# Graph network and expert mixture: the padded copy of x replaced by a gather by node numbers

**Trace summary.** One profiled execution on the slowest core, in us unless ns is written; L12 is line 12 of the kernel. 1 busy time (PEld: TensorE's weight loads), 2 busy tenths in 40 slices (PEclk: granted clock), 3 DMA queues, 4 the chain that ended last, 5 costly groups with the idle time before them and its releaser, 6 DMA issues. The chain is left out here.

```text
span 3362.0 us, 55541 instructions
## 1 busy us (share of the span) xinstructions
PE 3113.0 (93%) x18917; PEld 1986.4 (59%) x18917; DVE 1903.1 (57%) x3069; ACT 1148.4 (34%) x1357; POOL 1896.1 (56%) x1804
## 2 busy tenths in 40 slices
PE   1669999999999999879999999999999998689998
PEld 1346767676767676545666666666666653345665
DVE  4974444444444444357787777777777772101332
ACT  3742232223322222225444444444444441111000
POOL 3357777777777777277666666666666631100000
PEclk9889999999999999999999999999999999899999
DMA  7689999999999999399999889988988979999996
GB/s 281 234 294 365 326 330 323 332 320 335 321 339 320 335 322 332 126 333 365 312 306 308 308 309 311 311 307 306 306 311 308 309 249 344 309 339 260 269 275 167
DMA packets 341258, 1021.87 MB, mean 304 GB/s; under 512 B 146808, under 2 KB 150162, under 8 KB 332016
## 3 DMA queue, kind: packets, MB, share of 16 engines
q0 software_dynamic: 137376, 664.09, 56.9%
q1 hardware_dynamic: 185768, 303.65, 27.8%
q10 hardware_dynamic: 17848, 50.60, 4.5%
HBM read 876.65 MB, written 135.08 MB: 301 GB/s over the span
## 5 line engine op out<-in xcount | busy, mean ns | idle before, releaser
L1458 POOL DMA_INDIRECT xs<-table,idx x833 | 879.1, 1055 | 484.2 <-PE m_part L1635 278.1
L977 POOL DMA_INDIRECT xs<-table,idx x833 | 922.8, 1108 | 299.8 <-issue 189.9
L1635 PE MATMUL m_part<-xs 128*128 128x512 f16 (+1 forms) x3332 | 587.2, 328 | 29.4 <-DMA xs<-table,idx 23.3
L1232 PE MATMUL a_part<-xs 128*128 128x512 f16 (+1 forms) x3332 | 584.2, 329 | 28.9 <-DMA xs<-table,idx 18.3
L1212 PE MATMUL a_ps_o<-Ws,xs 128*128 128x512 f16 x3528 | 590.8, 326 | 3.4 <-ACT xs L1044 2.0
L1635 PEld LDWEIGHTS m_part<-xs 128*128 128x128 f16 x3332 | 418.3, 142 | 168.1 <-issue 49.2
L1232 PEld LDWEIGHTS a_part<-xs 128*128 128x128 f16 x3332 | 414.5, 142 | 158.9 <-issue 41.2
L1212 PEld LDWEIGHTS a_ps_o<-Ws,xs 128*128 128x128 f16 x3528 | 345.5, 98 | 228.8 <-issue 3.5
L1664 PE MATMUL m_ps_l<-xs,m_xT 128*128 128x512 f16 x1764 | 388.7, 379 | 0.2
L1651 PE MATMUL m_ps_s<-dw_mem,xn_mem 128*128 128x512 f16 x1296 | 312.0, 380 | 3.1 <-DVE xs L1525 3.0
L1664 PEld LDWEIGHTS m_ps_l<-xs,m_xT 128*128 128x128 f16 x1764 | 172.2, 98 | 207.5 <-issue 1.5
(11 more groups left out here) (407 smaller groups left out, 3679.5 us busy)
## 6 DMA issues: line engine op xcount, KB each, us to landing
xs<-in_L_ffn_w_dram SPq DMA_DIRECT2D x64, 1152.0 KB, 10.7
xs<-table SPq DMA_DIRECT2D x98, 384.0 KB, 6.2
xs<-table,idx POOLq DMA_INDIRECT x1666, 5.5
cw_dram<-xs SPq DMA_DIRECT2D x49, 512.0 KB, 5.9
table<-arena SPq DMA_DIRECT2D x49, 384.0 KB, 2.7
table<-xs SPq DMA_DIRECT2D x49, 384.0 KB, 4.6
xs<-x_pad SPq DMA_DIRECT2D x49, 384.0 KB, 5.8
x_dram<-xs SPq DMA_DIRECT2D x49, 384.0 KB, 5.9
```

What stands on the lines that cost most here:

```text
L977: pool.indirect_dma_start(out=ring[:, t, :], out_offset=None, in_=table, in_offset=bass.IndirectOffsetOnAxis(ap=idx[:, k:k + 1], axis=0)). ...
L1232: mm = nc.tensor.matmul(part[:, bass.ds(to + a, z - a)], pick[:, i % 2, :, t], ring[:, n % RING, half * D + a:half * D + z], start=False, ...
L1458: pool.indirect_dma_start(out=ring[:, t, :], out_offset=None, in_=table, in_offset=bass.IndirectOffsetOnAxis(ap=idx[:, n:n + 1], axis=0)). ...
L1635: mm = nc.tensor.matmul(part[:, bass.ds(off + at, e - f)], pick[:, i % 2, :, t], ring[:, n % RING, half * D + f:half * D + e], start=False ...
```

**Old kernel.**

- median of 3 runs: 3364.0 us (3360.77 to 3366.35)
- profiled execution: 3363.81 us, span 3362.0 us
- PE / DVE / ACT / POOL busy: 93% / 57% / 34% / 56%
- mean granted clock of TensorE: 0.975
- DMA: 1021.87 MB, mean 304 GB/s
- indirect gathers on POOL: 833 a layer, 1108 ns each in the first, 1055 ns in the second

**Reference program.**

```python
def gcn_conv(x, W, b, src, dst, n_nodes):
    h = x @ W
    deg = jax.ops.segment_sum(jnp.ones_like(dst, dtype=h.dtype), dst, num_segments=n_nodes)
    dinv = jnp.where(deg > 0, jax.lax.rsqrt(deg), 0.0)
    norm = dinv[src] * dinv[dst]
    msgs = h[src] * norm[:, None]
    out = jax.ops.segment_sum(msgs, dst, num_segments=n_nodes)
    return out + b
...
x = x + gcn(relu(gcn(layernorm(x))))           # self loops included
x = x + soft_mixture(layernorm(x))             # 32 experts, 32 slots each
```

**Patch.** The copies into x_pad are gone. The first layer makes, once, the node numbers of every bin's block: the block numbers come from the table's packed word (VectorE), one matmul with ones spreads them over the partitions, and VectorE makes 128 * block + partition, at most N - 1. The second layer loads a bin's rows of x by an indirect DMA of GpSimd with these numbers, issued behind the bin's 13th row gather, in place of SyncE's load. GpSimd waits there for what SyncE waited for.

```diff
@@ -100,7 +100,6 @@
     tab_dram = nc.dram_tensor("tab_dram", (QC * P, 4), I32).ap()
     table1 = nc.dram_tensor("table1", (NBR * P, 2 * D), F16).ap()
-    x_pad = nc.dram_tensor("x_pad", (NBR * P, D), F32).ap()
     table2 = nc.dram_tensor("table2", (NBR * P, 2 * D), F16).ap()
     x2_dram = nc.dram_tensor("x2_dram", (NBR * P, D), F32).ap()
@@ -122,6 +121,7 @@
         lnf = sb("lnf", [P, NBR], F32)
         lnb = sb("lnb", [P, NBR], F32)
+        own_rows = lnb[:, :].bitcast(I32)
         xs = sb("xs", [P, NBR * D], F32)
         slots, phi_mem, misc_mem, rows_mem, sums_mem = pieces(xs, (DC * K, DC * K, 4 * D, CT * D, G * HC * D))
@@ -150,12 +150,12 @@
             dw_mem = mid.enter_context(nc.sbuf_tensor("dw_mem", [P, DW * 2 * K], F16))
-            second_layer(nc, table2, idx, dloc, tab, dinv_g, brow2, valid, phi_h, phi_l, scl, slots, ident16, iota_x,
-                         x_pad, x2_dram, cw_dram, rows_mem, sums_mem, misc_mem, w1, w2, w1_first, w1_second, w2_place, w1_in, w2_in,
+            second_layer(nc, table2, own_rows, idx, dloc, tab, dinv_g, brow2, valid, phi_h, phi_l, scl, slots, ident16, iota_x,
+                         x, x2_dram, cw_dram, rows_mem, sums_mem, misc_mem, w1, w2, w1_first, w1_second, w2_place, w1_in, w2_in,
@@ -892,6 +892,11 @@
         assert HIGH_AT + DC + 1 < NBR
         zeros = sb("zeros", [P, 1], F32)
+        part_no = sb("part_no", [P, 1], F32)
+        block_i = sb("block_i", [1, NBR], I32)
+        block_f = sb("block_f", [1, NBR], F32)
+        own_f = sb("own_f", [P, NBR], F32)
+        OWN_AT = 20
         ones32 = sb("ones32", [P, P], F32)
         f1 = sb("f1", [P, 1], F32)
@@ -918,7 +923,10 @@
         ps_o = ctx.enter_context(nc.psum_tensor("a_ps_o", [P, 1024], F32))
         gathered = [sem(f"gathered{t}") for t in range(RING)]
-        x_copied = sem("x_copied")
+        in_block = sem("in_block")
+        block_r = sem("block_r")
+        own_of = sem("own_of")
+        own_read = sem("own_read")
         self_in = [sem(f"self{s}") for s in range(2)]
         stored = [sem(f"stored{s}") for s in range(2)]
@@ -947,11 +955,6 @@
                         wait(sp, based, 2 * (i - 1))
                         sp.dma_start(own[:, i % 2, :], table[bass.ds(b * P, P), :]).then_inc(self_in[i % 2], 16)
-                    if i < NBR - 1:
-                        sp.dma_start(x_pad[i * P:(i + 1) * P, :], x[i * P:(i + 1) * P, :]).then_inc(x_copied, 16)
-                    if i == NBR - 1:
-                        sp.dma_start(x_pad[i * P:N, :], x[i * P:N, :]).then_inc(x_copied, 16)
-                        sp.dma_start(x_pad[N:NBR * P, :], x[0:NBR * P - N, :]).then_inc(x_copied, 16)
                     if i == 0:
                         sp.dma_start(brow[:, :], b1.rearrange("(o d) -> o d", o=1).to_broadcast([P, D])).then_inc(b_in, 16)
@@ -965,12 +968,12 @@
                         sp.wait_ge(t_lo, j + 1)
                         sp.dma_start(table2[bass.ds(b * P, P), :], stage[:, j % 2, :]).then_inc(stored[j % 2], 16)
-                sp.wait_ge(x_copied, 16 * (NBR + 1))
                 sp.wait_ge(stored[0], 16 * ((NBR + 1) // 2))
                 sp.wait_ge(stored[1], 16 * (NBR // 2))
 
             @block.gpsimd
             def _(pool):
+                pool.iota(part_no[:, :], [[1, 1]], base=0, channel_multiplier=1, allow_small_or_imprecise_dtypes=True).then_inc(in_block, 1)
                 for k in range(NT):
                     t = k % RING
@@ -1099,6 +1102,17 @@
                     v.nop().then_inc(bound_r, 1)
 
+                def own_blocks():
+                    link(v.tensor_scalar(block_i[:, :], tab[:, :].rearrange("o (b c) -> o b c", c=4)[:, :, 1], 63, None, ALU.bitwise_and))
+                    v.tensor_copy(block_f[:, :], block_i[:, :]).then_inc(block_r, 1)
+
+                def own_places():
+                    v.wait_ge(in_block, 1)
+                    v.wait_ge(own_of, 1)
+                    v.tensor_scalar(own_f[:, :], ps_o[:, 896:896 + NBR], float(P), part_no[:, 0:1], ALU.mult, ALU.add).then_inc(own_read, 1)
+                    v.wait_ge(own_read, 1)
+                    v.tensor_scalar(own_rows[:, :], own_f[:, :], float(N - 1), None, ALU.min)
+
                 def out_scales():
                     v.wait_ge(bound_s, 1)
@@ -1169,6 +1183,8 @@
                         if i == 1:
                             out_scales()
+                        if i == OWN_AT - 2:
+                            own_blocks()
                     j = i - 2
                     if j >= 0:
@@ -1194,6 +1210,8 @@
                                 v.scalar_tensor_tensor(W2s[1][:, c, :], Wf2[:, c * D:(c + 1) * D], sc2[:, 0:1], W2s[0][:, c, :],
                                                        ALU.mult, ALU.subtract).then_inc(lo2, 1)
+                        if i == OWN_AT - 1:
+                            own_places()
                         v.wait_ge(prod1, i + 1)
                         wait(v, h_lo, i)
@@ -1287,6 +1305,10 @@
                             pe.wait_ge(lo1, DC)
                             pe.wait_ge(bound_r, 1)
+                        if i == OWN_AT:
+                            pe.wait_ge(block_r, 1)
+                            nc.tensor.matmul(ps_o[:, 896:896 + NBR], ones32[0:1, :], block_f[:, :], start=True, stop=True).then_inc(own_of, 1)
+                            pe.wait_ge(own_read, 1)
                         product(vT, W1s).then_inc(prod1, 1)
                     steps(10, CT)
@@ -1323,6 +1345,7 @@
 
         RING = ROWS_RING
+        X_AT = 12
         UNITS = 2 * DC
         PER = UNITS // GB
@@ -1421,10 +1444,6 @@
                         sp.wait_ge(x2_r, j + 1)
                         sp.dma_start(x2_dram[bass.ds(b2 * P, P), :], xb[:, j % 2, :]).then_inc(x2_out[j % 2], 16)
-                    if i < NBR:
-                        wait(sp, xn_f, i - 1)
-                        wait(sp, x2_out[i % 2], 16 * (i // 2))
-                        sp.dma_start(xb[:, i % 2, :], x_pad[bass.ds(b * P, P), :]).then_inc(x_in[i % 2], 16)
                     k = i - 3
                     if k == NBR - 2:
@@ -1457,6 +1476,12 @@
                     pool.indirect_dma_start(out=ring[:, t, :], out_offset=None, in_=table,
                                             in_offset=bass.IndirectOffsetOnAxis(ap=idx[:, n:n + 1], axis=0)).then_inc(gathered[t], 16)
+                    i, t = divmod(n, CT)
+                    if t == X_AT:
+                        wait(pool, xn_f, i - 1)
+                        wait(pool, x2_out[i % 2], 16 * (i // 2))
+                        pool.indirect_dma_start(out=xb[:, i % 2, :], out_offset=None, in_=x,
+                                                in_offset=bass.IndirectOffsetOnAxis(ap=own_rows[:, i:i + 1], axis=0)).then_inc(x_in[i % 2], 16)
 
             @block.scalar
```

More of the change, by code:

```diff
@@ L152, in gnn_ffn @@
                 out2 = sbc("out2", [P, 1], F32)
-                first_layer(nc, x, x_pad, table1, table2, w_in, b1, b2, phi, scale, Ws, brow1, brow2, inv1, out2, idx, dloc, tab, dinv, dinv_as, dinv_s2,
+                first_layer(nc, table1, table2, own_rows, w_in, b1, b2, phi, scale, Ws, brow1, brow2, inv1, out2, idx, dloc, tab, dinv, dinv_as, dinv_s2,
                             dinv_g, phi_h, phi_l, scl, slots, phi_mem, ident16, iota_x, rows_mem, sums_mem, misc_mem)
@@ L855, in pieces, with first_layer @@
         at += n
-def first_layer(nc, x, x_pad, table, table2, w_in, b1, b2, phi, scale, Ws, brow, brow2, inv, out2, idx, dloc, tab, dinv, dinv_as, dinv_s2,
+def first_layer(nc, table, table2, own_rows, w_in, b1, b2, phi, scale, Ws, brow, brow2, inv, out2, idx, dloc, tab, dinv, dinv_as, dinv_s2,
                 dinv_g, phi_h, phi_l, scl, phi_f, phi_mem, ident16, iota_x, rows_mem, sums_mem, misc_mem):
@@ L1309, in spread, with second_layer @@
     return rows.rearrange("p (d c) -> p c d", c=n)
-def second_layer(nc, table, idx, dloc, tab, dinv_g, brow, valid, phi_h, phi_l, scl, slots, ident16, iota_x, x_pad, x2_dram, cw_dram,
+def second_layer(nc, table, own_rows, idx, dloc, tab, dinv_g, brow, valid, phi_h, phi_l, scl, slots, ident16, iota_x, x, x2_dram, cw_dram,
                  rows_mem, sums_mem, misc_mem, w1, w2, w1_first, w1_second, w2_place, w1_in, w2_in, xn_mem, dw_mem):
```

**Predicted.** The prediction took TensorE to set the time in both graph layers. From 3364.0 us it took 2 for the copies, added 1 for the second layer's start and 0.7 for the stall: 3363.7 us, no measurable change, between 3357 and 3368.

**Outcome.** About level: a run takes 0.19% more time than it did.

The change made the kernel slower by 0.19%: 3370.8 us against 3364.0 us, medians of 41 and 42 runs, ratio 1.0019 with a 95% interval of 1.0013 to 1.0025 (4 to 8 us). The profiled execution took 3371.36 us. Of the 41 runs of the changed kernel two were slow (3913.5 and 9984.4 us, at granted clocks of 0.811 and 0.308); the ratio leaves them out, and the other 39 have a median of 3370.7 us. Single executions of one kernel scatter by about 4 us (standard deviation), so a trace alone can't carry a difference of this size; the repeated runs do, and the traces say where.

A forecast was written before the change was run, and what follows sets the result against it.

The forecast's parts named there:

- The extra 1.36 us fits: Second layer's bins: 18 gathers take 24.4 of 26.7 us, so one more gather fits; only the layer's start loses 1 us.
- The stall for the node numbers: First layer, where node numbers are made: one PE stall of about 0.7 us, from a VectorE operation and its handing over.
- The copies: First layer: removing 50 copies into x_pad gains 2 us at the start, where PE awaits first gathers, nothing in steady part.
- The rival: Second layer: DMA backs up GpSimd's queue, each x gather starves PE 1.36 us, 49 times, 67 us; chance of slower 0.10.

**Why the prediction was wrong.**

**The main cause.** The kernel lost 6.7 us (0.19%) because the extra gather of x sits in GpSimd's queue during the first six bins of the second layer, and GpSimd paces those bins. There it is never idle for more than 0.31 us between two gathers. It needs 23.2 us for the 17 gathers of a bin (139.5 us for six bins), and bins 1 to 4 took 23.3 to 24.7 us before. TensorE has room there. A steady bin of 27.27 us has 36 products for the mixture's slots, 8.7 us at the 312.0 us for 1296 in the page of before, and bins 1 to 4 have none, so I estimate 18.6 us of work for it. Its records show it busy for 21.2 of 23 us there (1505 to 1528 us), so its room is 2 to 5 us a bin and not known better. Each gather of x adds 1.25 us to GpSimd, six of them 7.5 us, and GpSimd's six bins grew from 139.5 to 147.0 us. All kernels side by side; GpSimd's first six bins run from the start of the layer's first row gather to that of the 103rd, and an iota is a small GpSimd instruction that starts no DMA:

| kernel | GpSimd, its first six bins | first layer's last sum to bin 8 | repeated runs, against before |
|---|---|---|---|
| before | 139.5 us | 275.2 us | |
| the change: x gathered in all 49 bins | 147.0 | 281.1 | +6.7 us |
| x gathered in the first six bins alone, SyncE loads the rest | 148.6 | 281.7 | +9.8 |
| SyncE loads the first six, x gathered in the other 43 | 138.7 | 272.4 | +2.3 |
| before, with six small gathers (4 KB each) | 146.7 | 279.9 | +4.9 |
| before, with 24 iotas in each of the six bins | 147.7 | 279.2 | +8.1 |
| before, with eight iotas in each | 138.9 | 273.5 | +3.4 |
| before, without the copies | 139.1 | 273.4 | -2.2 |

In the traces the stretch follows GpSimd's time: 272.4 to 275.2 us where its six bins took 138.7 to 139.5, and 279.2 to 281.7 where they took 146.7 to 148.6. It is so with 384 KB a gather, with 4 KB and with no transfer at all, so it is GpSimd's time and not the traffic. Two ends are open. The kernel with eight iotas was 3.4 us slower in the repeated runs (0.3 to 6.7), which its trace, the fastest of its 12 executions, doesn't show. And why some gathers hold GpSimd for 1.4 to 1.9 us instead of 0.95 no run shows; traffic may have a part in that. The Trainium skill bears on how to read a gather's row ("Perfetto Trace Analysis", section "DMA Instruction — SWDGE (GPSIMD)"): the profiled end of a DMA issued by GpSimd is when its cores have written the last descriptor, not when the data have moved. The trace agrees: most gathers take 0.95 us on POOL and land 5.0 us after their issue (the median), and a small one took 0.96 us on POOL too.

**"The extra 1.36 us fits", with 1 us lost at the layer's start: this is the step that failed.** The first half was right: 40 steady bins took 1090.87 us before and 1090.83 after. The second half took the start for one event, the tiles behind the first gather of x. It is a stretch of six bins in which GpSimd has no time to spare, so each bin pays anew. The prediction had divided the time from the first to the last load of x by 48 and so got a mean bin of 26.7 us, against which its 24.4 us for 18 gathers had room. The mean hid four bins of 23.3 to 24.7 us (and one of 29.0) behind 43 of 27.27, and in those four there was next to none. The term was put at 1 us; the trace pair has 5.9 us. In the repeated runs the changed kernel and the one with SyncE loading the first six bins differ by 4.8 us (3370.8 and 3365.9), and the kernel with only these six gathers lies 7.5 us above the latter (3373.4).

**The stall for the node numbers, put at 0.7 us**, was 1.5 us: bin 19 to 20 of the first layer took 25.61 instead of 24.10 us, in every kernel that made the numbers. PE waited 1.0 us of it for VectorE, and the small matmul took 0.42 us, which the estimate had left out. The mechanism was right, and the size was put at half. The iota ahead of the first gather took 0.13 us.

**The copies, put at 2 us of gain**, all of it at the start of the first layer, and nothing in the steady bins: right as far as it can be seen. Left out alone they gave 2.2 us by the medians, with an interval from 6 us faster to 1 us slower, and the steady bins stayed at 24.10 us. 38 MB less traffic bought next to nothing, since TensorE waited 0.8 us in all for gathered rows from 250 to 1420 us.

**The rival**, a GpSimd without slack that starves TensorE in all 49 bins and costs 67 us, had the consequence right and the extent wrong: six bins, not 49. Its reason, DMA that backs up GpSimd's queue, is not shown; the 1.25 us of a gather are enough.

Together: 1.5 us for the stall and 4.8 to 7.5 for the gathers, less 0 to 3 for the copies, is 3.3 to 9.0 us, and 6.7 was measured. The parts are not known better than that. The forecast of 3363.7 us fell 7.1 us short: about 4 to 6.5 of them are the gathers at the layer's start and 0.8 the stall. With these two alone the forecast would have been 3368.3 to 3371 us, above its range of 3357 to 3368. In the trace pair another 1.4 us were lost behind the last bin, in the experts, which the change doesn't touch.

**What to carry to other kernels.**

Cost an extra instruction on an engine against every kind of iteration, the first ones of a pipeline apart, and not against the mean: an engine with 4 us of slack in a steady bin had none in the bins before the last stages had work. An added gather costs the issuing engine its time even if it moves nearly nothing (1.25 us or a little more here, for 384 KB and for 4 KB), so it belongs where that engine has room. Here SyncE's loads in the first six bins brought the time back to 3365.9 us, with GpSimd gathering afterwards; that run read rows of the second table in place of x, so a kernel for use still needs a source with full blocks for SyncE. Traffic taken away where the matmul engine waits for nothing bought nothing that could be measured.

**What the runs showed of the hardware.**

Most gathers of 128 rows held GpSimd 0.95 us, and the next followed 0.30 us later, with rows of 3072 bytes and of 32 bytes alike. In the kernel before, 19 of the first 102 of the second layer took over 1.2 us, up to 1.66; the six small ones took 941 to 1562 ns. A stretch can thus be full of gathers while POOL reads as 78% busy (101.10 of 130 us). With iotas put in between, fewer gathers were long (12 of 102 with eight a bin, 15 with 24). An iota of 128x1 took 132 ns alone; 24 in a row took 1.95 us, 81 ns each. TensorE's granted clock in the 130 us at the start of the second layer was 0.94 before and 0.90 after, but also 0.90 in the kernel that lost nothing there, and 0.89 with eight iotas, whose trace shows no loss either. TensorE was idle for part of the window in all of them. So this small difference explains none of the loss.
